# A two-layer hypergraph convolution: TensorE's small blocks placed side by side, edge weights applied on ScalarE, a group's output rows normalised one loop iteration later

## The chip, the cores and the metric

One core of one Trainium2 chip. The metric is the device time in microseconds (us). The kernel before takes 566.89 us, the median of 3 runs (566.75 to 567.06).

## The reference, cut to what matters

For each of 128 graphs there are 128 nodes with 256 features, `x[n]`, and a 128 x 128 matrix `adj[n]` of which many entries are zero.

```
def hypergraph_conv(x, adj, W, b):
    H  = (adj != 0)
    w  = adj.reshape(N, -1)[:, :C]                  # first row of adj
    xw = einsum('ncd,hd->nch', x, W)
    Dn = inverse_or_0(einsum('nce,ne->nc', H, w))
    Be = inverse_or_0(H.sum(axis=1))
    m  = Be[:, :, None] * einsum('nce,nch->neh', H, xw)
    return Dn[:, :, None] * einsum('nce,neh->nch', H, m) + b

h = relu(hypergraph_conv(x, adj, W1, b1))           # 512 wide
h = layer_norm(h, gamma, beta)
y = hypergraph_conv(h, adj, W2, b2)                 # 256 wide
out = layernorm(x + (y + x))
```

## The kernel before, in words

**Tiling.** Four graphs form a group; there are 32 groups. The five engine programs each run one `iteration` per group: two written out, a hardware loop of 13 turns with two iterations in each (off 0 and 1, for the two buffers of a pair), four written out at the end. Waits on semaphores set the order between engines, and the order of the calls inside `iteration` sets the order on each engine. SyncE (SP) issues all transfers.

**The work of a group.** The symmetric part of both convolutions is one matrix per graph, A = D H B H^T. VectorE makes the 0/1 matrix (`incidence`), TensorE transposes it (`turn_incidence`, L857), ScalarE copies the result out in two types (`copy_inc_t_bf`, `copy_inc_t`), TensorE counts and weighs rows and columns (`sums`, L872, L874), VectorE takes the inverses (`inverses`, L608 to L616), the edges are multiplied by their inverse count (`weigh_edges`, L357 on GpSimd), TensorE forms H B H^T (`square_incidence`, L888) and VectorE multiplies it by D (`scale_at`, L631, tile `at_sb`). All of this runs two to three groups ahead.

TensorE then forms u = x A (`make_u`, L898), the hidden layer (`hidden`, four blocks of 6 products, L917), the second layer (`second`, four blocks b of 12 products, L951, into the PSUM tile `ps_v`), and mixes it with A (`mix`, L969, into the bank `ps_y`). Precision is kept by splitting a float32 tile into a high part (ScalarE, `*_hi`) and the remainder (`*_lo`: `u_lo` and `h_lo` on VectorE, `v_lo` and `at_lo` on GpSimd).

**The layer norm of the hidden rows** is applied behind the second layer. The mean comes as an extra column of `second`. The squares are made on ScalarE (`square`), added on GpSimd (`add_pair`, `add_squares`), transposed by TensorE into the bank `ps_adj` (`turn_squares`, L931, ahead of the last block of `second`) and summed by VectorE (`sum_squares`, L649). `h_variance` (L656 to L666) gives `h_var`, GpSimd raises it to the power -0.5 (`h_scale`, L378, tile `h_rstd`), VectorE scales the rows (`v_rows`, L677, `v_sb`), ScalarE takes `v_hi` (L496) and GpSimd `v_lo` (L349). Only then can `mix` finish.

**The output norm.** VectorE forms z (`z_rows`, L685) and its moments, GpSimd the reciprocal root (`z_scale`, L385, L388), VectorE the shift (`z_shifts`, L706), and ScalarE writes the rows (`normalise`, L510, four activations), all for the group before the current one, `off - 1`.

**The order on each engine, in the loop.** GpSimd: `h_scale`, `edge_columns` (a copy of 12 columns, L334), `weigh_edges`, `residual` 0 (L328), `low_v` 0 and 1, `residual` 1, two `add_pair`, `add_squares`, `z_scale`, `low_at`. VectorE: `h_variance`, `inverses`, `incidence`, `v_rows`, `scale_at`, `h_low` 0, z and moments, `h_low` 1, z and moments, variances, two `u_low`, `sum_squares`, `z_shifts`. ScalarE ends an iteration with `at_high` and `normalise`. TensorE: `sums`, hidden 0 and 1, `square_incidence`, hidden 2 and 3, mix 0 and 1, `make_u` 0, a piece of second 0, `make_u` 1, another piece, mix 2 and 3, `turn_incidence`, the rest of second 0, second 1 and 2, `turn_squares`, second 3.

The small products of TensorE stand in two other types than the large ones: bfloat16 in `turn_incidence` and `sums`, float32 in `square_incidence`, `make_u` and `turn_squares`; `hidden`, `second` and `mix` use float32r. The bank of the adjacency products is chosen by:

```
def adj_bank(k, off):
    return ps_y if isinstance(k, int) and grp(k, off) == 1 else ps_adj
```

Of the kernel before, what the change touches and what calls it, by code (L numbers as in the profile page):

```python
# [11 lines left out]
P = 128  # L12
# [4 lines left out]
def hypergraph_block(nc, x, adj, w1, b1, gamma, beta, w2, b2, out):  # L17
# [11 lines left out]
    with ctx:  # L29
# [82 lines left out]
        d_inv_rows = nc.dram_tensor("d_inv_rows", [2, P, G4], F32, kind="Internal").ap()  # L112

# [122 lines left out]
        def adj_bank(k, off):  # L236

            return ps_y if isinstance(k, int) and grp(k, off) == 1 else ps_adj

# [70 lines left out]
        def _(pool):  # L310
# [111 lines left out]
            def iteration(k, off, first, last):  # L422
                if first:
                    first_iteration(k, off)
                    return
                if last:
                    last_iteration(k, off)
                    return
                h_scale(k, off - 1, (0, 1))
                if exists(k, off + 3):  # L430
                    edge_columns(k, off + 3)
                if exists(k, off + 2):
                    weigh_edges(k, off + 2)
                residual(k, off, 0)
                low_v(k, off - 1, 0)
                low_v(k, off - 1, 1)
                residual(k, off, 1)
                add_pair(k, off, 0)
                add_pair(k, off, 1)
                add_squares(k, off)  # L440
                z_scale(k, off - 1, (0, 1))
                if not last:
                    low_at(k, off + 1)
# [9 lines left out]
        def _(act):  # L453
# [44 lines left out]
            def u_high(k, off):  # L498
                g = grp(k, off)
                wait(act, hid_done, HB * g)  # L500
                for db in range(DB):
                    wait(act, u_done, DB * g + db + 1)
                    nc.scalar.activation(u_hi[:, db], ps_hid[db][:, :], ACT.Copy).then_inc(u_hi_ready, 1)  # L503
# [19 lines left out]
            u_high(0, 0)  # L523
# [4 lines left out]
            def first_iteration(k, off):  # L528
# [18 lines left out]
                u_high(k, off + 1)  # L547
# [4 lines left out]
            def last_iteration(k, off):  # L552
                h_block(k, off, 0)
# [11 lines left out]
            def iteration(k, off, first, last):  # L565
# [3 lines left out]
                if last:  # L569
                    last_iteration(k, off)  # L570
                    return
                h_block(k, off, 0)
# [8 lines left out]
                square(k, off, 1)  # L581
                if exists(k, off + 3):
                    copy_inc_t_bf(k, off + 3)
                if not last:
                    u_high(k, off + 1)
# [10 lines left out]
        def _(dve):  # L596
# [22 lines left out]
            def scale_at(k, off):  # L619
# [11 lines left out]
                nc.vector.tensor_tensor(at_sb[:, p], adj_bank(k, off)[:, :].rearrange("p (j i) -> p j i", i=P), spread,  # L631
# [14 lines left out]
            def sum_squares(k, off):  # L646
                g = grp(k, off)
                wait(dve, sq_turned, g + 1)
                nc.vector.tensor_reduce(q_sum[:, :], ps_adj[:, :].rearrange("p (j i) -> p j i", i=P),  # L649
                                        AX.X, ALU.add).then_inc(q_summed, 1)  # L650

            def h_variance(k, off, halves):
# [7 lines left out]
                                               ALU.mult, ALU.mult).then_inc(mean_sq_ready, n)  # L660
                wait(dve, mean_sq_ready, done)
# [101 lines left out]
            def first_iteration(k, off):  # L763
# [16 lines left out]
                sum_squares(k, off)  # L780
# [8 lines left out]
            def last_iteration(k, off):  # L789
                h_variance(k, off - 1, (0, 1))  # L790
# [12 lines left out]
                h_variance(k, off, (0,))  # L803
                z_shifts(k, off - 1)

            def iteration(k, off, first, last):
# [6 lines left out]
                h_variance(k, off - 1, (0, 1))  # L813
                if exists(k, off + 2):
                    inverses(k, off + 2)
                if exists(k, off + 3):
                    incidence(k, off + 3)
                v_rows(k, off - 1, 0)
                v_rows(k, off - 1, 1)
                if not last:  # L820
                    scale_at(k, off + 1)
# [11 lines left out]
                sum_squares(k, off)  # L833
                z_shifts(k, off - 1)
# [3 lines left out]
            h_variance(PAIRS - 1, 1, (1,))  # L838
# [12 lines left out]
        def _(pe):  # L851
            def turn_incidence(k, off):
                g = grp(k, off)
                wait(pe, inc_ready, g + 1)
                wait(pe, at_ready, g - 1)
# [5 lines left out]
            def sums(k, off):  # L861
                g, bank = grp(k, off), adj_bank(k, off)
                wait(pe, inc_t_ready, g + 1)
                wait(pe, q_summed, g - 2)
# [13 lines left out]
            def square_incidence(k, off):  # L878
                g, p, bank = grp(k, off), off % 2, adj_bank(k, off)
# [3 lines left out]
                elif exists(k, off + 1):  # L883
                    wait(pe, sums_read, g + 2)
# [36 lines left out]
            def turn_squares(k, off):  # L921
                g = grp(k, off)
                wait(pe, sq_all_ready, g + 1)
                if exists(k, off + 3):
                    wait(pe, inc_t_ready, g + 4)
                elif exists(k, off + 1):
                    wait(pe, at_ready, g + 2)
                else:
                    wait(pe, q_summed, g)
                for j in range(G4):  # L930
                    last = nc.tensor.transpose(ps_adj[:, j * P:(j + 1) * P], sq_all[:, j * P:(j + 1) * P], ident[:, :])  # L931
# [141 lines left out]
            def iteration(k, off, first, last):  # L1073
# [10 lines left out]
                if not last:  # L1084
                    square_incidence(k, off + 1)
# [4 lines left out]
                if not last:  # L1090
                    make_u(k, off + 1, 0)
                second(k, off, 0, (0,))
                if not last:
# [35 lines left out]
```

## Time and profile before

| | us |
|---|---|
| median of 3 runs | 566.89 |
| the profiled execution | 567.04 |
| its span (first to last instruction) | 565.0 |
| TensorE products busy | 545.2 |
| TensorE weight loads busy | 497.9 |
| GpSimd busy | 491.9 |
| VectorE busy | 459.6 |
| ScalarE busy | 389.9 |

The granted TensorE clock is 0.995 of full speed over the span. PE stands for TensorE's products, PEld for its weight loads, DVE for VectorE, ACT for ScalarE, POOL for GpSimd. A busy time is the sum of the recorded durations, which overlap on an engine; "idle before" is time in which the engine had nothing under way. A timeline row gives the start, the duration (or the extent of several merged instructions), engine, line, operation, tiles written and read, count, and in brackets the idle time ahead of it with what ended it.

### The profile page before, as it was taken

The numbers are of one execution on the slowest core, as the hardware profiler recorded it, in microseconds if no ns is written. First come the engines' busy times: TensorE is split into PE (matmuls) and PEld (weight loads), VectorE is DVE, ScalarE is ACT, GpSimd is POOL, SyncE is SP. The second block draws the span as 40 slices with busy tenths as digits, with TensorE's granted clock in tenths as the row PEclk, the third lists the DMA queues.
The fourth block names the chain that finished last, engine by engine and source line by source line (L and its number), as shares of the span: only waits on it lengthen the run. The fifth ranks groups of instructions, "written<-read, shape, count | busy, mean of one in ns | idle before, by whom it ended". The sixth has DMA issues, their size and how long they took to land. (4 is left out here: it accounts for less than half of the span.)

```text
span 565.0 us, 13315 instructions
## 1 busy us (share of the span) xinstructions
PE 545.2 (96%) x4024; PEld 497.9 (88%) x4024; DVE 459.6 (81%) x986; ACT 389.9 (69%) x611; POOL 491.9 (87%) x430
## 2 busy tenths in 40 slices
PE   7889999999999999999999999999999999999983
PEld 6779999999999989999998999999999999999962
DVE  3787888888888888888888888888888888887866
ACT  3837786776687767668676667876766877676661
POOL 3568999999999999999999999999999999998963
PEclk9999999999999999999999999999999999999997
DMA  8232332332342223233233233323323422222112
GB/s 250 63 80 73 112 113 60 104 97 78 108 112 95 72 93 111 74 112 112 66 101 93 85 101 112 102 66 95 109 74 112 112 74 90 78 81 72 39 37 74
DMA packets 61032, 52.11 MB, mean 92 GB/s; under 512 B 6612, under 2 KB 56536, under 8 KB 61016
## 3 DMA queue, kind: packets, MB, share of 16 engines
q1 hardware_dynamic: 61016, 51.92, 31.1%
q8 instruction: 8, 0.13, 0.1%
q14 instruction: 8, 0.07, 0.0%
HBM read 35.06 MB, written 16.84 MB: 92 GB/s over the span
## 5 line engine op out<-in xcount | busy, mean ns | idle before, releaser
L951 PE MATMUL ps_v<-w_hi,h_hi 128*128 128x258 f32 x512 | 141.1, 297 | 0.3 <-ACT h_hi L467 0.3
L510 ACT ACTIVATE out_sb<-z_sb,z_shift,z_rstd 128x256 f32<-128x256 f32 x124 | 64.7, 594 | 102.9 <-DVE z_shift L706 102.9
L951 PE MATMUL ps_v<-w_lo,h_hi 128*128 128x256 f32 x512 | 133.0, 281 | 0.0
L365 POOL TENSOR_TENSOR sq_pair<-h_sq 128x512 f32<-128x512 f32 x64 | 109.1, 1724 | 8.7 <-ACT h_sq L472 8.4
L643 DVE TENSOR_TENSOR h_lo<-h_sb,h_hi 128x1024 fp32r<-128x1024 f32 x64 | 109.5, 1711 | 5.8 <-ACT h_hi L467 3.5
L349 POOL TENSOR_TENSOR v_lo<-v_sb,v_hi 128x512 fp32r<-128x512 f32 x61 | 106.8, 1771 | 1.8 <-ACT v_hi L496 1.8
L917 PE MATMUL hid<-u_hi,w_hi 128*128 128x512 f32 x256 | 106.8, 417 | 1.0 <-ACT u_hi L503 0.6
L951 PE MATMUL ps_v<-w_hi,h_lo 128*128 128x258 f32 x512 | 105.8, 288 | 1.0 <-DVE h_lo L643 1.0
L917 PE MATMUL hid<-u_hi,w_lo 128*128 128x512 f32 x256 | 100.8, 394 | 0.0
L951 PEld LDWEIGHTS ps_v<-w_hi,h_hi 128*128 128x128 f32 x512 | 97.4, 190 | 1.0 <-ACT h_hi L467 0.7
L459 ACT ACTIVATE h_sb<-hid,b_col 128x512 f32<-128x512 f32 x128 | 84.8, 681 | 17.4 <-PE hid L917 17.4
L951 PEld LDWEIGHTS ps_v<-w_lo,h_hi 128*128 128x128 f32 x512 | 96.7, 189 | 0.0
L328 POOL TENSOR_TENSOR xb_sb<-x_sb,b_half 128x512 f32<-128x512 f32 x64 | 82.7, 1292 | 0.0
L917 PE MATMUL hid<-u_lo,w_hi 128*128 128x512 f32 x256 | 80.6, 396 | 0.0
L951 PEld LDWEIGHTS ps_v<-w_hi,h_lo 128*128 128x128 f32 x512 | 78.6, 189 | 1.4 <-DVE h_lo L643 1.4
L898 PE MATMUL hid<-at_sb,x_sb 128*128 128x128 f32 x512 | 67.3, 275 | 1.4 <-DVE at_sb L631 1.4
L467 ACT ACTIVATE h_hi<-h_sb 128x1024 fp32r<-128x1024 f32 x64 | 67.6, 1056 | 1.0
L378 POOL TENSOR_TENSOR h_rstd<-h_var,minus_half 128x4 f32<-128x4 f32 (+1 forms) x33 | 37.9, 1148 | 34.4 <-DVE h_var L666 34.4
L685 DVE SCALAR_TENSOR_TENSOR z_sb<-xb_sb,ps_y 128x512 f32<-128x512 f32 x64 | 44.1, 688 | 28.4 <-PE ps_y L969 27.6
L898 PEld LDWEIGHTS hid<-at_sb,x_sb 128*128 128x128 f32 x512 | 62.6, 192 | 1.6 <-DVE at_sb L631 1.6
L472 ACT ACTIVATE h_sq<-h_sb 128x1024 f32<-128x1024 f32 x64 | 63.9, 1044 | 0.0
L677 DVE SCALAR_TENSOR_TENSOR v_sb<-ps_v,h_rstd,t_all 128x256 f32<-128x256 f32 x128 | 53.2, 478 | 7.3 <-POOL h_rstd L378 6.2
(115 smaller groups left out, 1069.1 us busy)
## 6 DMA issues: line engine op xcount, KB each, us to landing
x_sb<-in_x SPq DMA_DIRECT2D x32, 512.0 KB, 3.6
out<-out_sb SPq DMA_DIRECT2D x31, 512.0 KB, 3.4
adj_sb<-in_adj SPq DMA_DIRECT2D x32, 256.0 KB, 3.7
d_inv_all<-d_inv_rows SPq DMA_DIRECT2D x31, 256.0 KB, 3.4
w_rows<-in_L_gnn_W SPq DMA_DIRECT2D x2, 512.0 KB, 5.6
out<-out_sb SPq DMA_DIRECT2D x2, 256.0 KB, 2.1
d_inv_rows<-d_inv SPq DMA_DIRECT2D x31, 2.0 KB, 3.2
gamma_all<-in_L_gnn_gamma SPq DMA_DIRECT2D x1, 256.0 KB, 6.8
```

The source lines that it names most:

```text
L328: nc.gpsimd.tensor_tensor(xb_sb[:, p, 2 * q:2 * q + 2], x_sb[:, p, 2 * q:2 * q + 2], b2_half[:, :, :], ALU.add).then_inc(xb_ready, 1)
L349: nc.gpsimd.tensor_tensor(v_lo[:, rows], v_sb[:, rows], v_hi[:, rows].bitcast(F32), ALU.subtract).then_inc(v_lo_ready, 1)
L365: nc.gpsimd.tensor_tensor(sq_pair[:, i], h_sq[:, 2 * i], h_sq[:, 2 * i + 1], ALU.add).then_inc(pair_ready, 1)
L459: nc.scalar.activation(h_sb[:, hb], ps_hid[hb % 2][:, :], ACT.Relu, bias=b1_col[:, hb:hb + 1]).then_inc(h_ready, 1)
L467: nc.scalar.activation(h_hi[:, two], h_sb[:, two], ACT.Copy).then_inc(h_hi_ready, 1)
L472: nc.scalar.activation(h_sq[:, two], h_sb[:, two], ACT.Square).then_inc(sq_ready, 1)
L510: nc.scalar.activation(out_sb[:, p, b], z_sb[:, b], ACT.Identity, scale=z_rstd[:, b:b + 1], bias=z_shift[:, b:b + 1]).then_inc(out_ready, 1)
L643: nc.vector.tensor_tensor(h_lo[:, two], h_sb[:, two], h_hi[:, two].bitcast(F32), ALU.subtract).then_inc(h_lo_ready, 1)
L677: nc.vector.scalar_tensor_tensor(v_sb[:, b], ps_v[:, b, 0:d_in], h_rstd[:, b:b + 1], t_all[:, :], ALU.mult, ALU.add).then_inc(v_ready, 1)
L898: last = nc.tensor.matmul(ps_hid[db][:, j * P:(j + 1) * P], x_sb[:, p, j, db * P:(db + 1) * P], at_sb[:, p, j], start=True, stop=True)
L917: last = nc.tensor.matmul(acc[:, :], w[:, db, cols], u[:, db], start=(i == 0), stop=(i == len(terms) - 1))
L951: last = nc.tensor.matmul(ps_v[:, b, 0:n], h[:, hb, nodes_b], w[:, hb, 0:n], start=(piece == 0 and i == 0), stop=(piece == 2 and i == 1))
```

## The change

The second half of each split (`h_means` and `h_variances` for `h_variance`) is the code of before. Four things move. TensorE's small blocks stand next to each other: `turn_incidence` behind `square_incidence`, the two `make_u` together, `turn_squares` at the end, next to `sums` of the next iteration; to allow it, `square_incidence` and `turn_squares` use the bank `ps_y`, and `mix` waits for its readers. `weigh_edges` goes from GpSimd to ScalarE as four activations with a scale column. `sum_squares` and `z_shifts` go from the end of VectorE's iteration to the next one, behind the means, and `incidence` ahead of `inverses`. `normalise` goes from the end of ScalarE's iteration to the start of the next. GpSimd's `edge_columns` goes between the two `low_v`.

```diff
+        def square_bank(k, off):
+            return ps_adj if isinstance(k, int) and grp(k, off) == 0 else ps_y
+        def turned_bank(k, off):
+            return ps_adj if isinstance(k, int) and grp(k, off) == GROUPS - 1 else ps_y
...
 # GpSimd, iteration
                 h_scale(k, off - 1, (0, 1))
+                residual(k, off, 0)
+                low_v(k, off - 1, 0)
                 if exists(k, off + 3):
                     edge_columns(k, off + 3)
-                if exists(k, off + 2):
-                    weigh_edges(k, off + 2)
-                residual(k, off, 0)
-                low_v(k, off - 1, 0)
                 low_v(k, off - 1, 1)
...
 # ScalarE
+            def weigh_edges(k, off):
+                g, p = grp(k, off), off % 2
+                wait(act, inv_ready, g + 1)
+                wait(act, inc_t_ready, g + 1)
+                wait(act, s_done, g - 1)
+                for j in range(G4):
+                    last = nc.scalar.activation(edge_inc[:, p, j], inc_t[:, p, j], ACT.Copy, scale=inv[:, j:j + 1])
+                last.then_inc(edge_inc_ready, 1)
...
             def iteration(k, off, first, last):
+                if not (isinstance(k, int) and grp(k, off) < 2):
+                    normalise(k, off - 2)
                 h_block(k, off, 0)
...
                 square(k, off, 1)
+                u_high(k, off + 1, 0)
                 if exists(k, off + 3):
                     copy_inc_t_bf(k, off + 3)
-                if not last:
-                    u_high(k, off + 1)
+                u_high(k, off + 1, 1)
                 if exists(k, off + 3):
                     copy_inc_t(k, off + 3)
-                if not last:
-                    at_high(k, off + 1)
-                normalise(k, off - 1)
+                if exists(k, off + 2):
+                    weigh_edges(k, off + 2)
+                at_high(k, off + 1)
...
 # VectorE, iteration
-                h_variance(k, off - 1, (0, 1))
+                h_means(k, off - 1, (0, 1))
+                if not (isinstance(k, int) and grp(k, off) < 2):
+                    z_shifts(k, off - 2)
+                sum_squares(k, off - 1)
+                h_variances(k, off - 1, (0, 1))
+                if exists(k, off + 3):
+                    incidence(k, off + 3)
                 if exists(k, off + 2):
                     inverses(k, off + 2)
-                if exists(k, off + 3):
-                    incidence(k, off + 3)
                 v_rows(k, off - 1, 0)
...
+                u_low(k, off + 1, 0)
                 z_variances(k, off - 1, 0)
                 z_variances(k, off - 1, 1)
-                if not last:
-                    u_low(k, off + 1, 0)
-                    u_low(k, off + 1, 1)
-                sum_squares(k, off)
-                z_shifts(k, off - 1)
+                u_low(k, off + 1, 1)
...
 # TensorE
             def turn_squares(k, off):
                 g = grp(k, off)
                 wait(pe, sq_all_ready, g + 1)
-                if exists(k, off + 3):
-                    wait(pe, inc_t_ready, g + 4)
+                if isinstance(k, int) and g == 0:
+                    pe.wait_ge(t_ready, 1)
                 elif exists(k, off + 1):
-                    wait(pe, at_ready, g + 2)
+                    wait(pe, z_ready, 2 * g)
                 else:
-                    wait(pe, q_summed, g)
+                    wait(pe, sums_read, g + 1)
...
             def mix(k, off, b):
...
+                    if b == 0 and exists(k, off + 2):
+                        wait(pe, at_ready, g + 3)
+                    elif b == 0:
+                        wait(pe, q_summed, g + 1)
...
             def iteration(k, off, first, last):
...
                 hidden(k, off, 1)
-                if not last:
-                    square_incidence(k, off + 1)
+                square_incidence(k, off + 1)
+                if exists(k, off + 3):
+                    turn_incidence(k, off + 3)
                 hidden(k, off, 2)
                 hidden(k, off, 3)
                 mix(k, off - 1, 0)
                 mix(k, off - 1, 1)
-                if not last:
-                    make_u(k, off + 1, 0)
                 second(k, off, 0, (0,))
-                if not last:
-                    make_u(k, off + 1, 1)
-                second(k, off, 0, (1,))
+                make_u(k, off + 1, 0)
+                make_u(k, off + 1, 1)
                 mix(k, off - 1, 2)
                 mix(k, off - 1, 3)
-                if exists(k, off + 3):
-                    turn_incidence(k, off + 3)
-                second(k, off, 0, (2,))
+                second(k, off, 0, (1, 2))
                 second(k, off, 1)
                 second(k, off, 2)
+                second(k, off, 3)
                 turn_squares(k, off)
-                second(k, off, 3)
```

## Rows read from the trace of the kernel before

**Rows 1.** The page, busy time of each engine over the span.
```profile
PE 545.2 (96%) x4024; PEld 497.9 (88%) x4024; DVE 459.6 (81%) x986; ACT 389.9 (69%) x611; POOL 491.9 (87%) x430
```

**Rows 2.** Who waited for whom, 240 to 360 us: total, times, longest.
```profile
PEld ps_adj L931 <- POOL sq_all L372: 0.7, 3, 0.2
```

**Rows 3.** Instructions of L341, 50 to 521 us: shortest, median, longest ns; first, last start.
```profile
L341 POOL TENSOR_TENSOR at_lo<-at_sb,at_hi x29: 1282/1286/1289, 53.1 to 519.6; 128x512 fp32r<-128x512 f32 x29
```

**Rows 4.** Timeline of GpSimd, one iteration of the loop.
```profile
303.18 1.29 POOL L341 TENSOR_TENSOR at_lo<-at_sb,at_hi 128x512 fp32r<-128x512 f32 x1
305.51 1.16 POOL L378 TENSOR_TENSOR h_rstd<-h_var,minus_half 128x4 f32<-128x4 f32 x1 [1.04 <-DVE h_var L666]
306.47 0.21 POOL L334 COPY group_w<-edge_parts 128x12 bf16 x1
306.63 1.04 POOL L357 TENSOR_TENSOR edge_inc<-inc_t,inv 128x512 f32<-128x512 f32 x1
307.63 1.29 POOL L328 TENSOR_TENSOR xb_sb<-x_sb,b_half 128x512 f32<-128x512 f32 x1
308.88 3.53 POOL L349 TENSOR_TENSOR v_lo<-v_sb,v_hi 128x512 fp32r<-128x512 f32 x2
...
319.81 1.28 POOL L341 TENSOR_TENSOR at_lo<-at_sb,at_hi 128x512 fp32r<-128x512 f32 x1
```

**Rows 5.** Timeline of VectorE, the same iteration.
```profile
302.64 0.69 DVE L649 TENSOR_REDUCE q_sum<-ps_adj 128x4 f32<-128x512 f32 x1 [0.94 <-PE ps_adj L931]
303.25 1.24 DVE L706 SCALAR_TENSOR_TENSOR z_shift<-z_mv,z_rstd 128x4 f32<-128x4 f32 x1
...
304.92 0.16 DVE L663 SCALAR_TENSOR_TENSOR h_raw<-q_sum,mean_sq 128x4 f32<-128x4 f32 x1
305.19 0.17 DVE L666 TENSOR_SCALAR h_var<-h_raw 128x4 f32<-128x4 f32 x1
...
306.00 0.16 DVE L616 SCALAR_TENSOR_TENSOR d_inv<-sums,inv 128x4 f32<-128x4 f32 x1
306.20 0.43 DVE L602 TENSOR_SCALAR inc_bf<-adj_sb 128x512 bf16<-128x512 f32 x1
```

**Rows 6.** Timeline of ScalarE, the same iteration.
```profile
304.60 2.09 ACT L510 ACTIVATE out_sb<-z_sb,z_shift,z_rstd 128x256 f32<-128x256 f32 x4 [3.15 <-DVE z_shift L706]
...
317.44 0.65 ACT L490 ACTIVATE at_hi<-at_sb 128x512 fp32r<-128x512 f32 x1
```

**Rows 7.** Timeline of TensorE, float32r products behind float32 ones, in the loop.
```profile
290.26 1.05 PE L888 MATMUL ps_adj<-edge_inc,inc_t 128*128 128x128 f32 x8
291.07 0.48 PE L917 MATMUL hid<-u_hi,w_hi 128*128 128x512 f32 x1
291.38 0.39 PE L917 MATMUL hid<-u_hi,w_lo 128*128 128x512 f32 x1
291.61 0.40 PE L917 MATMUL hid<-u_hi,w_hi 128*128 128x512 f32 x1
```

**Rows 8.** Timelines of GpSimd, VectorE, ScalarE, in group 30's iteration.
```profile
521.95 1.01 POOL L378 TENSOR_TENSOR h_rstd<-h_var,minus_half 128x4 f32<-128x4 f32 x1 [1.04 <-DVE h_var L666]
...
524.79 1.31 POOL L349 TENSOR_TENSOR v_lo<-v_sb,v_hi 128x512 fp32r<-128x512 f32 x1 [0.59 <-ACT v_hi L496]
...
522.99 1.66 DVE L677 SCALAR_TENSOR_TENSOR v_sb<-ps_v,h_rstd,t_all 128x256 f32<-128x256 f32 x4 [1.19 <-POOL h_rstd L378]
...
524.09 0.63 ACT L496 ACTIVATE v_hi<-v_sb 128x512 fp32r<-128x512 f32 x1
```

**Rows 9.** Timelines of VectorE and GpSimd in the first iteration.
```profile
28.47 0.97 DVE L616 SCALAR_TENSOR_TENSOR d_inv<-sums,inv 128x4 f32<-128x4 f32 x1
...
26.80 2.63 POOL L365 TENSOR_TENSOR sq_pair<-h_sq 128x512 f32<-128x512 f32 x2 [3.75 <-ACT h_sq L472]
```

**Rows 10.** Timeline of TensorE, bfloat16 products behind float32 ones.
```profile
23.79 1.05 PE L888 MATMUL ps_y<-edge_inc,inc_t 128*128 128x128 f32 x8
24.68 0.24 PE L872 MATMUL ps_adj<-count_w,inc_bf 128*128 128x3 bf16 x4
```

More of the change, by code:

```diff
@@ L496, in v_high, with u_high @@
                 nc.scalar.activation(v_hi[:, rows], v_sb[:, rows], ACT.Copy).then_inc(v_hi_ready, 1)
-            def u_high(k, off):
+            def u_high(k, off, db):
                 g = grp(k, off)
                 wait(act, hid_done, HB * g)
-                for db in range(DB):
-                    wait(act, u_done, DB * g + db + 1)
-                    nc.scalar.activation(u_hi[:, db], ps_hid[db][:, :], ACT.Copy).then_inc(u_hi_ready, 1)
+                wait(act, u_done, DB * g + db + 1)
+                nc.scalar.activation(u_hi[:, db], ps_hid[db][:, :], ACT.Copy).then_inc(u_hi_ready, 1)
+            def weigh_edges(k, off):
[6 more added lines that the diff above has]
+                last.then_inc(edge_inc_ready, 1)
             def normalise(k, off):
@@ L522, in _ @@
             nc.scalar.activation(w1_hi[:, 1], ps_v[:, 1], ACT.Copy).then_inc(w1_hi_ready, 1)
-            u_high(0, 0)
+            for db in range(DB):
+                u_high(0, 0, db)
             copy_inc_t_bf(0, 1)
@@ L546, in first_iteration @@
                 at_high(k, off)
-                u_high(k, off + 1)
+                for db in range(DB):
+                    u_high(k, off + 1, db)
                 copy_inc_t_bf(k, off + 3)
@@ L571, in iteration @@
                     return
+                if not (isinstance(k, int) and grp(k, off) < 2):
+                    normalise(k, off - 2)
                 h_block(k, off, 0)
@@ L660, in h_variance, with h_variances @@
                                                ALU.mult, ALU.mult).then_inc(mean_sq_ready, n)
+            def h_variances(k, off, halves):
+                g, cols, n = grp(k, off), slice(2 * halves[0], 2 * halves[-1] + 2), len(halves)
+                done = 2 * g + halves[-1] + 1
                 wait(dve, mean_sq_ready, done)
@@ L802, in last_iteration @@
                 sum_squares(k, off)
-                h_variance(k, off, (0,))
+                h_means(k, off, (0,))
+                h_variances(k, off, (0,))
                 z_shifts(k, off - 1)
@@ L812, in iteration @@
                     return
-                h_variance(k, off - 1, (0, 1))
+                h_means(k, off - 1, (0, 1))
+                if not (isinstance(k, int) and grp(k, off) < 2):
+                    z_shifts(k, off - 2)
+                sum_squares(k, off - 1)
+                h_variances(k, off - 1, (0, 1))
+                if exists(k, off + 3):
+                    incidence(k, off + 3)
                 if exists(k, off + 2):
                     inverses(k, off + 2)
-                if exists(k, off + 3):
-                    incidence(k, off + 3)
                 v_rows(k, off - 1, 0)
                 v_rows(k, off - 1, 1)
-                if not last:
-                    scale_at(k, off + 1)
+                scale_at(k, off + 1)
                 h_low(k, off, 0)
@@ L854, in turn_incidence @@
                 wait(pe, inc_ready, g + 1)
-                wait(pe, at_ready, g - 1)
+                if isinstance(k, int) and g == 2:
+                    pe.wait_ge(at_ready, 1)
+                elif not (isinstance(k, int) and g < 2):
+                    wait(pe, sums_read, g)
                 for j in range(G4):
@@ L863, in sums @@
                 wait(pe, inc_t_ready, g + 1)
-                wait(pe, q_summed, g - 2)
                 if isinstance(k, int) and g < 4:
```

21 lines of the change are left out of this document (8 added, 13 removed).

## The prediction

> **What bounds the kernel now.** I read the page, the table of who waited for whom, and then the timelines of all engines side by side over one iteration of the loop. The page says TensorE: its products are busy for 545.2 of 565.0 us [rows 1]. The waits say something else. In seven iterations TensorE's weight loads waited 0.7 us, in `turn_squares`, and for GpSimd's `sq_all` [rows 2]: 0.1 us an iteration. Two things therefore end at about the same time, TensorE's own work and a round through GpSimd.
>
> The round is the stricter one. `at_lo` starts 29 times between 53.1 and 519.6 us, every 466.5/28 = 16.66 us [rows 3]. From the end of one `at_lo` (304.47) to the end of the next (321.09) are 16.62 us, in three pieces [rows 4]: 1.04 us of idle GpSimd until `h_rstd`; 3.37 us from there to the first `v_lo`; 12.21 us of unbroken work to the end of `at_lo`. The idle piece is no wait for TensorE. `z_shift` writes 4 columns and takes 1.24 us, and ends at 304.49, 0.02 us after `at_lo` [rows 4, 5]: VectorE stands still while GpSimd works. The means and the variance, which `h_rstd` needs, are queued behind it. Another 4-column instruction, `d_inv`, took 0.97 us and ended at 29.44, while two `sq_pair` ran to 29.43 [rows 9]. The Trainium skill, "SBUF — State Buffer", section "SBUF: two separate sides", states this as a rule: VectorE (with two SBUF inputs) and GpSimd share a port pair under an exclusive lock, and the later one blocks fully. By that rule the round stays closed after the change too, and the trace agrees in both rows.
>
> So the question is not what the change does to TensorE, but what it does to those three pieces.
>
> **TensorE.** A float32r product of 512 columns starts 0.23 us behind its predecessor, but the first one behind float32 work takes 0.31 us to the next (291.07, 291.38, 291.61) [rows 7]: 0.08 us per return to float32r. Before there are six returns an iteration (behind `sums`, `square_incidence`, each `make_u`, `turn_incidence`, `turn_squares`), after it three: 0.24 us saved. But bfloat16 now follows float32 twice (`turn_incidence`, `sums`). Eight float32 products take 0.81 us to the next product when float32r follows [rows 7] and 0.89 us when bfloat16 does [rows 10], so perhaps 0.08 us comes back each time. Bounds for TensorE's saving: 0.08 to 0.24 us. Its work is now 16.66 - 0.1 = 16.56 us; after, 16.32 to 16.48, nearer 16.4. That is a floor, and what is saved above it is paid only if the round gets shorter too.
>
> **First piece, end of `at_lo` to `h_rstd`.** After the change VectorE's order is means, `z_shift`, `q_sum`, `h_raw`, `h_var`. `z_shift` needs `z_rstd`, which GpSimd finishes directly ahead of `at_lo`, whose input is long there; so `at_lo` keeps winning and `z_shift` ends 0.0 to 0.1 us behind it. `q_sum` (0.69) was done before `at_lo` ended; now it stands in the piece. It reads PSUM and is not held up: at 302.64 it ran beside GpSimd. Then a step of 0.1 to `h_raw`, 0.27 from there to `h_var`, and 0.32 from there to `h_rstd` [rows 4, 5]. Lower end: 0.69 + 0.27 + 0.32 = 1.28; upper, with both steps of 0.1, 1.48. I take 1.36, as such steps overlap in part; that is 0.32 more than the 1.04 of before. `q_sum` should not wait for TensorE: it could start 1.83 us ahead of the end of `at_lo` (302.64 and 304.47) [rows 4, 5], and `turn_squares` comes later by the 12 products of `second` 3, half as wide as those of [rows 7], so 12 x 0.12 = 1.4 us.
>
> **Second piece, `h_rstd` to the first `v_lo`.** `weigh_edges` leaves GpSimd (1.00 us from its start to the next) and `edge_columns` moves behind `v_lo` (0.16 us) [rows 4]. This does not save 1.16 us: `v_lo` also waits for `v_rows` and `v_hi`. The iteration of group 30 has neither of the two instructions and shows what is left: 521.95 to 524.79, 2.84 us, with GpSimd idle for 0.59 and the release from ScalarE's `v_hi` (524.09, 0.63 long) [rows 8]. So 3.37 becomes 2.84, a gain of 0.53. It could be 0.1 better, as `v_hi` there also stood behind ScalarE's own work, or 0.2 worse, since `incidence` (0.43) [rows 5] now runs ahead of `inverses`, beside the start of `h_rstd`, and could hold its read by the same lock. These two I set against each other: 2.84, with ends 2.74 and 3.04.
>
> **Third piece.** Unchanged but for `edge_columns` between the two `v_lo`. There `h_lo` (VectorE) is pending and takes the lock; the pair of `v_lo` takes 3.53 us for that reason, against 1.31 for one alone [rows 4, 8]. If the small copy is blocked too, it adds its 0.16; if not, it vanishes in the wait. `group_w` ran 0.21 us with `incidence` ending beside it [rows 4, 5], which does not decide it. Ends 0 and 0.26 (its 0.21 and a step); I take 0.16: 12.37.
>
> **Sum.** 1.36 + 2.84 + 12.37 = 16.57 us, against 16.66: 0.09 us less. Times 28 iterations: 2.5 us. The ends: 1.28 + 2.74 + 12.21 = 16.23, below TensorE's floor, so 16.32; and 1.48 + 3.04 + 12.47 = 16.99.
>
> **What costs nothing, and what covers it.** `weigh_edges` on ScalarE: four activations of 128 columns. Four of 256 columns with two columns as operands take 2.09 us [rows 6]: the upper end; half of it, by their columns alone, is the lower; I take 1.6. They stand ahead of `at_hi`, which ended at 318.09, 1.72 us ahead of `at_lo`, and ScalarE no longer waits for `turn_incidence` in that stretch. Even 2.09 leaves `at_lo` about on time. If this cover were gone, each 0.1 us late would be 0.1 us of the round. `normalise` an iteration later moves nothing: before, it waited 3.15 us at the end of an iteration for `z_shift` and ran from 304.60 to 306.69, in fact at the start of the next one [rows 6]. After, it runs at that very place, ahead of the same `h_block` 0, and SP's store behind it goes out as before. `mix` now waits for `scale_at`, which stands directly behind `v_rows` as `v_hi` does, for which `mix` waits anyway. The first piece of `second` 0 comes earlier in TensorE's order by one `make_u`, eight products like the 0.81 us of [rows 7], and meets `h_lo` 0; there TensorE will wait instead of at `turn_squares`.
>
> **Ends of the kernel.** The last iteration goes through the first piece once more while TensorE waits for it: + 0.3 us. The profiled execution took 567.04 us, 2.04 more than its span and 0.15 more than the median. 567.04 - 2.5 + 0.3 = 564.8 us: **564.8**.
>
> **The rivals.**
> 1. *The round gets short enough and TensorE's work is the bound.* For it: GpSimd loses 1.00 us of work, and if `h_rstd` is not held and the copy hides, the sum is 16.23. Against: it needs all three lower ends. Period 16.36: 28 x 0.30 = 8.4 less, 558.9 us. Chance 0.22.
> 2. *`d_inv` loses the port.* `d_inv` has two SBUF inputs and stands in VectorE's queue ahead of `v_rows`. Before, it started 0.81 us behind `h_var`; with `incidence` ahead of it, 0.81 + 0.43 = 1.24. GpSimd's next large instruction used to be `edge_inc`; now it is `xb_sb`, which starts 0.32 + 0.96 = 1.28 us behind `h_var` [rows 4, 5]. The margin is 0.04 us. If `xb_sb` is first, `d_inv` ends with it, 1.29 us later, as it did behind `sq_pair` [rows 9], and `v_rows`, `v_hi` and `v_lo` follow: some 1.2 us an iteration. In every iteration that is 33.6 us, 598; in every other, 582. For it: the margin. Against: `incidence` may hold up `h_rstd` itself and with it `xb_sb`, which widens the margin to 0.2. Chance 0.13.
> 3. *The gain of the second piece is eaten whole*: the first piece at 1.48 and `h_rstd` held, 1.48 + 3.0 + 12.37 = 16.85, or 28 x 0.19 = 5.3 us more, 572.7. Chance 0.08, at the end of the main case.
> 4. *The change does nothing*: the periods agree to 0.03 us, 567. Chance 0.05.
>
> **The numbers.** The main case has 0.52; its period of 16.45 to 16.75 gives 561.4 to 569.9 us. A measurement of this kernel can tell about 0.2%, 1.1 us, from no change. Of the main case two thirds lie below 565.8, a fifth within 1.1 us of 566.9, the rest above. Faster: 0.35 + 0.22 = 0.57. Same: 0.11 + 0.05 = 0.16, and 0.01 from case 3: 0.17. Slower: 0.06 + 0.13 + 0.07 = 0.26. The range for 8 in 10 goes from case 1 with TensorE's best saving, 28 x 0.34 = 9.5 less, 557.8, rounded down to 557, to case 3, 573; it leaves out case 2 and little else.
>
> **What would show it.** Right: `at_lo` every 16.5 to 16.65 us; `z_shift` (or the mean's square ahead of it) still ending with `at_lo`; GpSimd idle 1.3 to 1.5 us ahead of `h_rstd` and about 0.5 ahead of the first `v_lo`; TensorE waiting for `h_lo`, not for `sq_all`. The forecast is wrong if `d_inv` shows a mean well over 0.2 us (case 2), if TensorE waits for nothing (case 1), or if ScalarE's four activations make `at_lo` wait for `at_hi`.

## The result

The changed kernel takes 571.53 us (median of 4 runs, 570.99 to 572.19) against 566.82 us for the kernel before in the same comparison: a ratio of 1.0081, 95% interval 1.0067 to 1.0096. It is slower by 0.8%, inside the predicted range of 557 to 573 us and on the wrong side of no change. Its profiled execution took 571.96 us, its span is 569.9 us. First the busy times of the page, then `at_lo` on GpSimd between 50 and 521 us (count, durations in ns, first and last start):

```profile
span 569.9 us, 13436 instructions
...
PE 548.0 (96%) x4024; PEld 502.6 (88%) x4024; DVE 448.6 (79%) x986; ACT 418.1 (73%) x727; POOL 469.8 (82%) x401
```
```profile
L349 POOL TENSOR_TENSOR at_lo<-at_sb,at_hi x28: 1271/1282/1285, 52.4 to 507.0; 128x512 fp32r<-128x512 f32 x28
```

GpSimd has lost 22 us of busy time against [rows 1], and yet the period of the loop went up: 454.6/27 = 16.84 us, against 16.67 over the same 27 intervals of the kernel before (53.1 to 503.1; 16.66 over 28 of them [rows 3]). That is 0.17 us a round and 4.5 us in all, and the two profiled executions differ by 4.9. The rest is at the ends: the first of these `at_lo` starts 0.6 us earlier than before (52.42 and 53.05), and the stretch behind the last `at_lo` of the kernel is 1.1 us longer (30.4 against 29.3). GpSimd's timeline over one round, and the start of the next:

```profile
305.27 1.28 POOL L349 TENSOR_TENSOR at_lo<-at_sb,at_hi 128x512 fp32r<-128x512 f32 x1
307.96 1.24 POOL L386 TENSOR_TENSOR h_rstd<-h_var,minus_half 128x4 f32<-128x4 f32 x1 [1.41 <-DVE h_var L688]
309.18 1.28 POOL L336 TENSOR_TENSOR xb_sb<-x_sb,b_half 128x512 f32<-128x512 f32 x1
310.94 1.30 POOL L357 TENSOR_TENSOR v_lo<-v_sb,v_hi 128x512 fp32r<-128x512 f32 x1 [0.48 <-ACT v_hi L501]
312.19 1.19 POOL L342 COPY group_w<-edge_parts 128x12 bf16 x1
313.34 1.30 POOL L357 TENSOR_TENSOR v_lo<-v_sb,v_hi 128x512 fp32r<-128x512 f32 x1
...
322.01 1.28 POOL L349 TENSOR_TENSOR at_lo<-at_sb,at_hi 128x512 fp32r<-128x512 f32 x1
324.71 1.25 POOL L386 TENSOR_TENSOR h_rstd<-h_var,minus_half 128x4 f32<-128x4 f32 x1 [1.41 <-DVE h_var L688]
...
327.90 1.30 POOL L357 TENSOR_TENSOR v_lo<-v_sb,v_hi 128x512 fp32r<-128x512 f32 x1 [0.68 <-ACT v_hi L501]
```

Read it by the three pieces of the prediction [rows 4]. From the end of `at_lo` (306.55) to `h_rstd`: 1.41 us, was 1.04. From there to the first `v_lo`: 2.98 us, and 3.19 in the next round. Before, this piece took turns too: 3.37, as in the round of [rows 4], and 3.48. From `v_lo` to the end of `at_lo` (323.29): 12.35 us, was 12.21. In the mean of the loop that is 1.41 + 3.08 + 12.35 = 16.84, against 1.04 + 3.42 + 12.21 = 16.67. VectorE beside it:

```profile
305.36 0.16 DVE L674 TENSOR_SCALAR h_mean<-ps_v 128x4 f32<-128x4 f32 x1 [2.08 <-PE ps_v L977]
305.62 0.95 DVE L677 SCALAR_TENSOR_TENSOR mean_sq<-h_mean 128x4 f32<-128x4 f32 x1
306.50 0.15 DVE L728 SCALAR_TENSOR_TENSOR z_shift<-z_mv,z_rstd 128x4 f32<-128x4 f32 x1
306.57 0.68 DVE L667 TENSOR_REDUCE q_sum<-ps_y 128x4 f32<-128x512 f32 x1
307.38 0.16 DVE L685 SCALAR_TENSOR_TENSOR h_raw<-q_sum,mean_sq 128x4 f32<-128x4 f32 x1
307.65 0.17 DVE L688 TENSOR_SCALAR h_var<-h_raw 128x4 f32<-128x4 f32 x1
307.92 0.43 DVE L620 TENSOR_SCALAR inc_bf<-adj_sb 128x512 bf16<-128x512 f32 x1
...
308.91 0.16 DVE L634 SCALAR_TENSOR_TENSOR d_inv<-sums,inv 128x4 f32<-128x4 f32 x1
...
311.86 1.47 DVE L661 TENSOR_TENSOR h_lo<-h_sb,h_hi 128x1024 fp32r<-128x1024 f32 x1
```

Four columns of `mean_sq` take 0.95 us and end at 306.57, 0.02 behind `at_lo`: the stall of `z_shift` [rows 5] has passed to the instruction ahead of it, and `q_sum`, which waits for nothing, is queued behind. The means had come from TensorE 1.2 us before `at_lo` ended. `incidence` runs from 307.92 to 308.35, and `h_rstd`, issued beside it, takes 1.24 us where 1.01 is its length alone [rows 8]. The 12-column copy `group_w` takes 1.19 us while `h_lo` has the port, and 0.21 before [rows 4]. The waits of 240 to 360 us (total, times, longest) have TensorE waiting for `h_lo`, not for `sq_all` [rows 2]. In `second` (L977) the gaps ahead of its weight loads come to 2.3 us in seven iterations, 0.33 each ("issue": the profile names no releaser), where it was 0.1 before:

```profile
POOL v_lo L357 <- ACT v_hi L501: 4.0, 7, 0.7
PEld ps_v L977 <- issue: 2.3, 7, 0.5
...
PE ps_v L977 <- DVE h_lo L661: 0.8, 3, 0.3
```

### The profile page after: what moved, and what is told of

It reads as the page before. It is cut to its first block and busy times, and to the rows that moved or that the text cites. A ratio compares the mean times of both kernels' runs of the same rounds, so it can differ in the third digit from the quotient of the medians.

```text
span 569.9 us, 13436 instructions
## 1 busy us (share of the span) xinstructions
PE 548.0 (96%) x4024; PEld 502.6 (88%) x4024; DVE 448.6 (79%) x986; ACT 418.1 (73%) x727; POOL 469.8 (82%) x401
## 3 DMA queue, kind: packets, MB, share of 16 engines
HBM read 35.06 MB, written 16.84 MB: 91 GB/s over the span
## 5 line engine op out<-in xcount | busy, mean ns | idle before, releaser
L977 PE MATMUL ps_v<-w_hi,h_hi 128*128 128x258 f32 x512 | 136.2, 287 | 4.4 <-DVE h_lo L661 3.3
L977 PE MATMUL ps_v<-w_lo,h_hi 128*128 128x256 f32 x512 | 133.4, 282 | 0.0
L373 POOL TENSOR_TENSOR sq_pair<-h_sq 128x512 f32<-128x512 f32 x64 | 111.0, 1753 | 7.6 <-ACT h_sq L477 7.6
L661 DVE TENSOR_TENSOR h_lo<-h_sb,h_hi 128x1024 fp32r<-128x1024 f32 x64 | 112.3, 1755 | 3.8 <-ACT h_hi L472 3.1
L977 PEld LDWEIGHTS ps_v<-w_hi,h_hi 128*128 128x128 f32 x512 | 97.5, 190 | 10.0 <-issue 9.3
L977 PE MATMUL ps_v<-w_hi,h_lo 128*128 128x258 f32 x512 | 103.8, 284 | 1.0 <-DVE h_lo L661 1.0
L977 PEld LDWEIGHTS ps_v<-w_lo,h_hi 128*128 128x128 f32 x512 | 96.2, 188 | 0.0
L357 POOL TENSOR_TENSOR v_lo<-v_sb,v_hi 128x512 fp32r<-128x512 f32 x61 | 80.7, 1323 | 17.5 <-ACT v_hi L501 17.5
L464 ACT ACTIVATE h_sb<-hid,b_col 128x512 f32<-128x512 f32 x128 | 80.8, 673 | 5.7 <-PE hid L943 5.6
L977 PEld LDWEIGHTS ps_v<-w_hi,h_lo 128*128 128x128 f32 x512 | 78.8, 189 | 1.4 <-DVE h_lo L661 1.4
L386 POOL TENSOR_TENSOR h_rstd<-h_var,minus_half 128x4 f32<-128x4 f32 (+1 forms) x33 | 39.1, 1185 | 45.8 <-DVE h_var L688 45.8
L924 PE MATMUL hid<-at_sb,x_sb 128*128 128x128 f32 x512 | 62.4, 275 | 1.4 <-DVE at_sb L649 1.4
L924 PEld LDWEIGHTS hid<-at_sb,x_sb 128*128 128x128 f32 x512 | 59.9, 192 | 1.6 <-DVE at_sb L649 1.6
L943 PEld LDWEIGHTS hid<-u_lo,w_hi 128*128 128x128 f32 x256 | 48.1, 188 | 11.6
```

The costliest lines, as they stand in the source:

```text
L357: nc.gpsimd.tensor_tensor(v_lo[:, rows], v_sb[:, rows], v_hi[:, rows].bitcast(F32), ALU.subtract).then_inc(v_lo_ready, 1)
L373: nc.gpsimd.tensor_tensor(sq_pair[:, i], h_sq[:, 2 * i], h_sq[:, 2 * i + 1], ALU.add).then_inc(pair_ready, 1)
L464: nc.scalar.activation(h_sb[:, hb], ps_hid[hb % 2][:, :], ACT.Relu, bias=b1_col[:, hb:hb + 1]).then_inc(h_ready, 1)
L661: nc.vector.tensor_tensor(h_lo[:, two], h_sb[:, two], h_hi[:, two].bitcast(F32), ALU.subtract).then_inc(h_lo_ready, 1)
L924: last = nc.tensor.matmul(ps_hid[db][:, j * P:(j + 1) * P], x_sb[:, p, j, db * P:(db + 1) * P], at_sb[:, p, j], start=True, stop=True)
L943: last = nc.tensor.matmul(acc[:, :], w[:, db, cols], u[:, db], start=(i == 0), stop=(i == len(terms) - 1))
```

## The experiments

Twelve kernels, each beside the kernel before. The period is that of `at_lo`, from its first and last start between 50 and 505 us. The fences show the loop's code and leave out the `if exists(...)` in front of the moved calls. Theory A is that of the prediction: the round through GpSimd sets the period, and TensorE's own work lies just below it.

**The copy first.** `edge_columns` back to its old place.

```diff
                 h_scale(k, off - 1, (0, 1))
+                edge_columns(k, off + 3)
                 residual(k, off, 0)
                 low_v(k, off - 1, 0)
-                edge_columns(k, off + 3)
                 low_v(k, off - 1, 1)
```

> The changed kernel with edge_columns back directly behind h_scale on GpSimd, its place before the change. Theory A (the round through GpSimd sets the period; the copy now stands behind h_lo and waits for the port): in the changed kernel group_w takes 1.19 us beside h_lo and the third piece, first v_lo to the end of at_lo, 12.36 us; behind h_scale the copy falls into the 0.5 us that GpSimd waits for v_hi. Third piece 12.2 us, second unchanged within 0.1, period 16.85 to about 16.70, time 571.5 to 567.3 us. Theory B (TensorE's new order costs the time, by its wait for h_lo): no change, 571.5. Theory C (the copy hides in the wait for the port): no change in the third piece.

567.32 us, ratio 0.9997 (0.9988 to 1.0006). `group_w` takes 0.19 us and the period is 450.8/27 = 16.70. Moving one 12-column copy is worth 0.14 us a round and brings the kernel level with the one before. Theory C is out, and so is B as the whole cause.

**Incidence last.** The order of before, `inverses` then `incidence`.

```diff
-                incidence(k, off + 3)
                 inverses(k, off + 2)
+                incidence(k, off + 3)
                 v_rows(k, off - 1, 0)
```

> The changed kernel with incidence back behind inverses on VectorE. Theory A: h_rstd, 1.25 us in the changed kernel, is held while incidence has the port; with incidence later it is held less, 1.02 to 1.16 us, the second piece goes from 3.09 to about 2.95 us, the period from 16.85 to 16.7, the time from 571.5 to about 568. If the length of h_rstd has another cause, nothing moves: 571.5. Theory B (TensorE): 571.5, as turn_incidence then waits no less.

570.32 us, 1.0053 (1.0040 to 1.0067); period 437.1/26 = 16.81. Only 0.03 us, a miss by four fifths. There `incidence` reaches the end of `h_rstd` in place of its beginning, and `h_rstd` takes 1.16 and 1.25 us in turn, where it took 1.24 and 1.25. The second piece is 2.90 and 3.20, against 2.98 and 3.19: it got shorter in every other round only.

```profile
307.31 1.16 POOL L386 TENSOR_TENSOR h_rstd<-h_var,minus_half 128x4 f32<-128x4 f32 x1 [1.41 <-DVE h_var L688]
...
310.21 1.31 POOL L357 TENSOR_TENSOR v_lo<-v_sb,v_hi 128x512 fp32r<-128x512 f32 x1 [0.64 <-ACT v_hi L501]
```

**The same load on TensorE, in both kernels.**

```diff
+                for _ in range(3):
+                    nc.tensor.matmul(ps_v[:, 3, 384:512], ident[:, :], ident[:, :], start=True, stop=True)
                 second(k, off, 3)
```

> The changed kernel with three products of 128 columns in float32 added ahead of the last block of second, into unused columns of ps_v: 0.3 us of TensorE work and one more change of type (0.08 us) an iteration. They compute nothing that is used. Theory A: TensorE has 0.3 to 0.4 us to spare in an iteration, so 571.5 to 573.5 us. Theory B (TensorE's work or order is the bound): 28 times 0.38, 582 us.

> The kernel before with the same three products at the same place, next to turn_squares, so without a new change of type: 0.3 us an iteration. There TensorE had only 0.1 us to spare. Theory A with two rounds almost level: 0.2 us an iteration more, 566.8 to 572.4 us. If the change had saved TensorE nothing, this kernel and the one with the load in the changed kernel would be slowed alike.

580.32 us, 1.0230 (1.0216 to 1.0244) in the changed kernel, period 445.3/26 = 17.13; 581.56 us, 1.0251 (1.0237 to 1.0265) in the kernel before, period 446.2/26 = 17.16. Both went further up than expected, since the load was not 0.3 us: each float32 product leaves two records, so the three have six, and the last run of this section puts them at 0.67 us. Read so, the changed kernel paid 0.29 of 0.67 and had 0.38 us to spare, close to the gaps of 0.33 in its weight loads; the kernel before paid 0.50 and had 0.17. There the load stands next to `turn_squares`, which is then 0.06 us shorter (0.35 to the next product, 0.41 without the load), so the load is nearer 0.61 and the spare time lies between 0.11 and 0.17. The changed kernel's spare time is what the expectation said; the absolute times are not. In neither loaded kernel does TensorE wait between 240 and 360 us.

**Edge weights back on GpSimd**, behind `h_scale`, as the one instruction of before.

```diff
                 h_scale(k, off - 1, (0, 1))
+                weigh_edges(k, off + 2)
                 residual(k, off, 0)
...
                 copy_inc_t(k, off + 3)
-                weigh_edges(k, off + 2)
                 at_high(k, off + 1)
```

> The changed kernel with weigh_edges back on GpSimd, directly behind h_scale, as one instruction of 1.04 us. Theory A: GpSimd waits about 0.55 us for v_hi in the changed kernel; of the 1.0 us of work that comes back only what goes beyond that wait counts. The second piece goes from 3.08 to about 3.25 us, the period from 16.84 to 17.0, the time from 571.5 to 576. If GpSimd's work counted whole, it would be 28 x 1.0 us, 599. If TensorE or ScalarE were the bound: 571.5 or less, as ScalarE gets 1.3 us back.

583.69 us, 1.0294 (1.0278 to 1.0310); period 447.9/26 = 17.23, so 0.39 us for an instruction of 1.0, not 0.17. GpSimd's timeline has the reason:

```profile
314.35 1.24 POOL L386 TENSOR_TENSOR h_rstd<-h_var,minus_half 128x4 f32<-128x4 f32 x1 [1.41 <-DVE h_var L688]
315.57 1.03 POOL L365 TENSOR_TENSOR edge_inc<-inc_t,inv 128x512 f32<-128x512 f32 x1
316.57 1.29 POOL L336 TENSOR_TENSOR xb_sb<-x_sb,b_half 128x512 f32<-128x512 f32 x1
317.83 1.29 POOL L357 TENSOR_TENSOR v_lo<-v_sb,v_hi 128x512 fp32r<-128x512 f32 x1
```

Before the change the next instruction started 0.96 us behind `h_rstd` (306.47 and 305.51) [rows 4], here 1.22. Held at its end, `h_rstd` lets its successor on GpSimd start on time; held at its start, it passes the delay on. The second piece is 3.48 us, GpSimd's own work without a pause: 1.22 + 1.00 + 1.26.

**The sum of squares early.** Only VectorE's order is changed; `h_means` keeps the mean, and its second half, `mean_sq`, is called as `h_mean_squares`.

```diff
                 h_means(k, off - 1, (0, 1))
-                z_shifts(k, off - 2)
                 sum_squares(k, off - 1)
+                h_mean_squares(k, off - 1, (0, 1))
+                z_shifts(k, off - 2)
                 h_variances(k, off - 1, (0, 1))
```

> The changed kernel with VectorE's order h_mean, sum_squares, mean_sq, z_shift, h_raw, h_var in place of h_mean, mean_sq, z_shift, sum_squares, h_raw, h_var. Theory A: mean_sq (two SBUF inputs) stands still until at_lo ends and holds up q_sum, which reads PSUM and needs no port. With q_sum ahead of it the 0.69 us run beside at_lo: first piece from 1.41 to 0.8 to 1.0 us, h_rstd starts 0.4 to 0.6 us earlier. The round would be 16.3 to 16.4 us, under TensorE's own work of about 16.45 us, so TensorE takes over: period 16.45 to 16.55, time 560 to 563 us. Theory B (TensorE's new order or ScalarE sets the time): 571.5.

561.22 us, 0.9901 (0.9886 to 0.9916); period 445.1/27 = 16.49. A hit in the time and in the mechanism: with 0.69 us of `q_sum` run beside `at_lo`, the kernel is 10 us faster than the changed one. Together with the copy first:

> The same with edge_columns also directly behind h_scale on GpSimd. Theory A: the round loses another 0.14 us but TensorE's work is already the bound, so only 0 to 0.1 us an iteration: 559 to 562 us, faster than the kernel before and than the changed one. If the two edits add up in full (0.14 x 28), there is no floor by TensorE: 4 us under the run without the copy's move.

560.68 us, 0.9889 (0.9874 to 0.9904); period 444.6/27 = 16.47. The two edits, worth 0.35 and 0.14 us apart, give 0.37 together: there is a floor. Between 240 and 360 us TensorE waits for nothing in this kernel, nor in the one with the sum early alone. This is the fastest kernel of the study, 1.1% under the kernel before. VectorE and then GpSimd in it:

```profile
299.18 0.69 DVE L667 TENSOR_REDUCE q_sum<-ps_y 128x4 f32<-128x512 f32 x1 [0.20 <-PE ps_y L965]
299.79 0.15 DVE L681 SCALAR_TENSOR_TENSOR mean_sq<-h_mean 128x4 f32<-128x4 f32 x1
299.86 0.15 DVE L732 SCALAR_TENSOR_TENSOR z_shift<-z_mv,z_rstd 128x4 f32<-128x4 f32 x1
```
```profile
298.50 1.28 POOL L349 TENSOR_TENSOR at_lo<-at_sb,at_hi 128x512 fp32r<-128x512 f32 x1
300.62 1.24 POOL L386 TENSOR_TENSOR h_rstd<-h_var,minus_half 128x4 f32<-128x4 f32 x1 [0.84 <-DVE h_var L692]
```

`q_sum` starts 0.6 us ahead of the end of `at_lo` (299.78), on TensorE's release, `mean_sq` takes 0.15, and the first piece is 0.84.

**Incidence away from h_rstd**, behind the first `v_rows`, with `turn_incidence` behind the two `make_u`.

```diff
-                incidence(k, off + 3)
                 inverses(k, off + 2)
                 v_rows(k, off - 1, 0)
+                incidence(k, off + 3)
                 v_rows(k, off - 1, 1)
...
                 square_incidence(k, off + 1)
-                turn_incidence(k, off + 3)
...
                 make_u(k, off + 1, 1)
+                turn_incidence(k, off + 3)
```

> The changed kernel with incidence behind the first v_rows, so that it runs beside no part of h_rstd, and turn_incidence behind the two make_u on TensorE, so that it does not wait for it. Theory A with the cause of the second piece in the lock: h_rstd 1.24 to 1.01 us, second piece 3.08 to 2.85 us, as in the iteration of group 30 of the kernel before; period 16.84 to 16.6, time 571.5 to 565. If h_rstd gets short but the second piece stays above 3.0, the excess sits between v_hi and v_lo or in the order of ScalarE.

578.56 us, 1.0201 (1.0187 to 1.0215); period 443.8/26 = 17.07. The cause was right, the time far off. GpSimd first, then VectorE:

```profile
311.55 1.01 POOL L386 TENSOR_TENSOR h_rstd<-h_var,minus_half 128x4 f32<-128x4 f32 x1 [1.41 <-DVE h_var L688]
...
314.30 1.31 POOL L357 TENSOR_TENSOR v_lo<-v_sb,v_hi 128x512 fp32r<-128x512 f32 x1 [0.50 <-ACT v_hi L501]
315.53 0.21 POOL L342 COPY group_w<-edge_parts 128x12 bf16 x1
315.68 1.30 POOL L357 TENSOR_TENSOR v_lo<-v_sb,v_hi 128x512 fp32r<-128x512 f32 x1
```
```profile
313.38 0.70 DVE L620 TENSOR_SCALAR inc_bf<-adj_sb 128x512 bf16<-128x512 f32 x1
...
315.78 2.28 DVE L661 TENSOR_TENSOR h_lo<-h_sb,h_hi 128x1024 fp32r<-128x1024 f32 x1
```

`h_rstd` is 1.01 us and the second piece 2.75, in the mean of the loop 2.85. But `h_lo` is now issued at 315.78, behind the first `v_lo` and the copy; the second `v_lo` has the port, and `h_lo` takes 2.28 us. TensorE waits up to 0.9 us for it. The next run puts `incidence` behind `h_low` 0 and leaves the rest:

```diff
                 v_rows(k, off - 1, 0)
-                incidence(k, off + 3)
                 v_rows(k, off - 1, 1)
                 scale_at(k, off + 1)
                 h_low(k, off, 0)
+                incidence(k, off + 3)
```

> The changed kernel with incidence behind h_low 0 on VectorE, and turn_incidence behind the two make_u as in the run with incidence behind the first v_rows. There the second piece fell to 2.84 us as expected, but h_lo 0 was issued after the first v_lo had ended, lost the port to the second one, ended about 1 us later, and TensorE waited for it; the period rose to 17.06. If that order is the cause of the rise, it is gone here: h_lo 0 in its old place, first piece back to 1.41, second 2.84; the third grows by up to 0.4, as incidence now takes the port between two GpSimd instructions: period 16.6 to 17.0, 565 to 575 us, TensorE waiting less than 0.5 us for h_lo. If the late turn_incidence is the cause, the period stays at 17.06 and TensorE's wait for h_lo stays at 1 us in every other iteration.

570.86 us, 1.0068 (1.0053 to 1.0082); period 436.9/26 = 16.80. So the lost place of `h_lo` was the cause of the rise, not the late `turn_incidence`, which stands where it stood. `h_rstd` stays at 1.01 us and the first `v_lo` starts 2.74 us behind it (307.46 and 310.20), but the second takes 1.48 in place of 1.30: `incidence` now takes the port there. What it gives back in one place it takes in another.

```profile
307.46 1.01 POOL L386 TENSOR_TENSOR h_rstd<-h_var,minus_half 128x4 f32<-128x4 f32 x1 [1.41 <-DVE h_var L688]
308.44 1.28 POOL L336 TENSOR_TENSOR xb_sb<-x_sb,b_half 128x512 f32<-128x512 f32 x1
310.20 1.30 POOL L357 TENSOR_TENSOR v_lo<-v_sb,v_hi 128x512 fp32r<-128x512 f32 x1 [0.48 <-ACT v_hi L501]
311.45 1.19 POOL L342 COPY group_w<-edge_parts 128x12 bf16 x1
312.60 1.48 POOL L357 TENSOR_TENSOR v_lo<-v_sb,v_hi 128x512 fp32r<-128x512 f32 x1
```

**One part of the change alone.** The kernel before, with `weigh_edges` on ScalarE ahead of `at_high`.

```diff
                 h_scale(k, off - 1, (0, 1))
                 edge_columns(k, off + 3)
-                weigh_edges(k, off + 2)
...
                 copy_inc_t(k, off + 3)
+                weigh_edges(k, off + 2)
                 at_high(k, off + 1)
```

> The kernel before with one part of the change alone: weigh_edges on ScalarE, ahead of at_high. Theory A: the second piece loses up to 0.4 us (3.43 to about 3.0, where v_hi becomes the release), the round goes from 16.67 to 16.3 us, and TensorE's own work in the old order, 16.55 us by the loaded run (17.15 less 0.6), is the bound: 563.5 to 564.5 us, 3 us faster than before. If the old order of TensorE cost nothing, it would reach the 560.7 us of the run with both mends. If GpSimd's round were not the bound before, nothing would move: 567.

562.18 us, 0.9917 (0.9898 to 0.9936); period 445.2/27 = 16.49. This part by itself is worth 0.8%, more than expected, and TensorE, which waits for nothing there between 240 and 360 us, does an iteration in its old order in 16.49 us, not 16.55. The rest of the change took it back.

**`at_lo` ahead of `z_scale`, and the load once more.** With both mends (the sum early and the copy first), `low_at` ahead of `z_scale`:

```diff
+                low_at(k, off + 1)
                 z_scale(k, off - 1, (0, 1))
-                low_at(k, off + 1)
```

> The run with sum_squares early and the copy first, and with low_at ahead of z_scale on GpSimd. Then only the two 4-column instructions of z_scale stand beside VectorE's chain, and nothing is held by at_lo. Theory A: TensorE is the bound there already (period 16.45), so nothing is gained: 560 to 561.5 us, with more idle time ahead of h_rstd. If the port still costs time in that kernel, 1 to 5 us less.

561.46 us, 0.9893 (0.9877 to 0.9909); period 444.4/27 = 16.46: nothing gained. `mean_sq` took 0.15 us with both mends already, so nothing was left that `at_lo` held up. The same three products in the kernel with both mends:

> The run with sum_squares early and the copy first, with the three unused float32 products ahead of the last block of second, 0.6 us and one change of type (0.08 us) by the two loaded runs. Theory A: TensorE has nothing to spare here, so all of it counts: 28 x 0.65 = 18 us more, 577 to 580 us, where the same load cost the changed kernel only 8.8 us. If something else bounds this kernel, less than 12 us.

581.65 us, 1.0252 (1.0237 to 1.0267); period 445.7/26 = 17.14, so 0.67 us more, where the changed kernel paid 0.29. The trace has the load itself:

```profile
291.03 0.83 PE L1138 MATMUL ps_v<-ident 128*128 128x128 f32 x6
291.62 0.37 PE L985 MATMUL ps_v<-w_hi,h_hi 128*128 128x258 f32 x1
291.82 0.28 PE L985 MATMUL ps_v<-w_lo,h_hi 128*128 128x256 f32 x1
```

It takes 0.59 us to the next product, and that one 0.20 to its successor in place of 0.12: 0.67. All of it counts: with both mends TensorE's work is the bound, at 16.47 us an iteration. The time rose by 21 us, 3 more than expected, as the load stands in 30 iterations and is 0.67 us long.

## Why the prediction was wrong

**What bounds the kernel** was right: the round through GpSimd before, with TensorE 0.11 to 0.17 us below it. The loads in three kernels show it, and so does the gain of `weigh_edges` alone.

**The step that failed is the second piece**, "`h_rstd` to the first `v_lo`": predicted 2.84 with ends 2.74 and 3.04, measured 2.98 and 3.19 in turn, so 3.08. Two allowances were set against each other, 0.1 better since `v_hi` had stood behind ScalarE's own work, and 0.2 worse if `incidence` held `h_rstd`. The second came true in full: `h_rstd` took 1.24 us against 1.01, and with `incidence` elsewhere the piece was 2.84 in the mean. The first came true in every other round: without the hold the piece is 2.75 and 2.95 in turn, 0.1 better and 0.1 worse. That their mean is the 2.84 read off group 30 is luck. Against the 16.57 of the sum the loop took 16.84; 0.24 of the 0.27 is this term.

After the change the piece is a chain through three engines, the end of `h_rstd`, `v_rows`, `v_hi`, `v_lo`, and not GpSimd's own work. It is the length of `h_rstd` plus 1.74 us in one round and plus 1.94 or 1.95 in the next, in the changed kernel (1.24 and 2.98; 1.25 and 3.19), with `incidence` last (1.16 and 2.90; 1.25 and 3.20) and with it behind `h_low` 0 (1.01 and 2.75; 1.01 and 2.95). What sets the two kinds of round apart was not tested. This is also why `incidence` last gained so little: a hold at the end of `h_rstd` counts here as much as one at its start.

The sum also compared the 16.57 with 16.66, the period over the whole loop, while its 3.37 came from the shorter kind of round; in the mean the piece was 3.42 before. The round that was taken apart has 16.62 us, so by it the forecast gain was 0.05 us a round and not 0.09.

**The first piece** was mis-sized by little: 1.36 predicted, 1.41 measured. It is 0.02 from the end of `at_lo` to `q_sum`, 0.68 for `q_sum`, a step of 0.13 to `h_raw`, then 0.27 and 0.31. The instruction held is `mean_sq`, not `z_shift`; the end is the same. **The third** was right, 12.37 and 12.35. That the copy "is blocked too" was an even question there; it is, for 1.0 us, of which 0.14 reaches the round.

**TensorE's saving** was put at 0.08 to 0.24 us and is at most 0.03: 16.49 us in the old order (weights on ScalarE alone), 16.47 in the new (both mends), TensorE waiting for nothing in either. It never touched the result, being under the round. The last section has what became of the three changes of type saved.

**What costs nothing** held. ScalarE's four activations took 1.3 us (1.6 taken), and `at_hi` ended 1.9 us ahead of `at_lo` (320.06 and 322.01). `normalise` begins where it began. The ends of the kernel, put at + 0.3 us, came to + 0.5 (0.6 less at the start, 1.1 more behind the last `at_lo`). **Rival 2**, `d_inv` losing the port, did not happen: `d_inv` at 308.91, `xb_sb` at 309.18. The margin of 0.04 us had become 0.27, by the very hold of `h_rstd` that was named against it. **Rival 3**, the gain of the second piece eaten whole, with 16.85 us and 572.7, is what happened; it was given 0.08. Its three numbers (1.48, 3.0, 12.37) came out as 1.41, 3.08, 12.35.

The forecast of a gain rested on 0.09 us in 16.66, between ends that were 0.67 apart. The chance of 0.57 for faster was too high for that.

## What to carry to other kernels

Follow the round that the loop really goes, across engines, and charge an instruction's move to the piece that it lands in: 0.69 us of `q_sum` had been free beside a GpSimd instruction and became part of the round, because a 4-column instruction that needs the shared port was put ahead of it. Put what was not held up (`q_sum`, which reads PSUM) ahead of what was, and small copies where their engine waits anyway. Where two engines share a port, the order of issue decides: `incidence` (0.4 us) ahead of `h_lo` made it miss its place between two GpSimd instructions and take 2.28 us for 1.47. And ask who waits for the end of a held instruction, and not only what its own engine runs next.

## What the runs showed of the hardware

**A hold at the end of a GpSimd instruction spares its successor, but not the engine that waits for its result.** `h_rstd` took 1.16 or 1.25 us before the change with the next instruction 0.96 us behind its start, and 1.24 us after it with the next one 1.22 us behind. With `incidence` last in the changed kernel it took 1.16 us and the next one came 0.98 us behind (308.29 and 307.31), yet `v_rows` began only at its end (308.50), and `v_lo` was as late as the 1.16 us make it. The Trainium skill, "SBUF — State Buffer", section "SBUF: two separate sides", lets the loser of the shared port stand still for the winner's whole instruction. The trace agrees for `mean_sq` (0.95 us, to the end of `at_lo`) and for the copy (1.19 us, against 0.19 when it stands behind `h_scale`).

**A change of type on TensorE is nearly free in this stream.** The return to float32r shows 0.08 us more to the next product, but the float32 block ahead of it is shorter by as much. In the changed kernel the two `make_u` side by side (16 records) take 1.71 us to the next product:

```profile
314.27 1.95 PE L924 MATMUL hid<-at_sb,x_sb 128*128 128x128 f32 x16
315.98 0.37 PE L999 MATMUL ps_y<-v_hi,at_hi 128*128 128x256 f32 x1
```

and `square_incidence` with bfloat16 behind it takes 0.88:

```profile
308.60 1.05 PE L914 MATMUL ps_y<-edge_inc,inc_t 128*128 128x128 f32 x8
309.48 0.39 PE L886 MATMUL ps_adj<-ident_bf,inc_bf 128*128 128x128 bf16 x4
```

In the kernel before, each block of 8 records took 0.81 us between float32r products [rows 7], so 1.62 for two: side by side they cost 0.09 more, and the bfloat16 pair 0.07. `turn_squares` ahead of bfloat16 takes 0.43 (305.08 and 305.51), against 0.41 before, ahead of float32r. So of the 0.24 us at three returns some 0.18 was lost there. This is read from the records of starts; no run measured a change of type by itself.
